# Zeros instead of ones in TensorE's filler matmuls, and 26 instead of 18 of them at the start

### What does this kernel compute?

```python
def _L0_xattn_ref(x, y, Wq, bq, Wk, bk, Wv, bv, Wo, bo):
    q = _split_heads(x @ Wq + bq)
    k = _split_heads(y @ Wk + bk)
    v = _split_heads(y @ Wv + bv)
    scores = jnp.einsum('bhqd,bhkd->bhqk', q, k) * scale
    weights = jax.nn.softmax(scores, axis=-1)
    out = jnp.einsum('bhqk,bhkd->bhqd', weights, v)
    out = out.transpose(0, 2, 1, 3).reshape(x.shape[0], x.shape[1], D_ATT)
    return out @ Wo + bo
...
x = x + _L0_xattn_ref(_layernorm(x, axis=-1), ctx_768, ...)
x = x + _L0_attn_ref(_layernorm(x, axis=-1), ...)   # cosine attention, then x + gelu(y @ W1 + b1) @ W2 + b2
x = x + _L0_ffn_ref(_layernorm(x, axis=-1), ...)    # relu(relu(x @ w1 + b1) @ w2 + b2) of the expert with the highest logit
```

### What was edited?

The filler matmuls multiply a tile of zeros, which GpSimd writes ahead of the ones; the first fill waits for that memset. WARM_UP goes from 9 to 13 calls (18 to 26 MATMUL instructions); the other fills keep their numbers. The ones are still used by the product that spreads the experts' indices, which now has a wait for them. To free a semaphore for the new memset, the steps of the division in the cosine attention share one, with counts of two instead of one each.

```diff
--- before.py
+++ after.py
@@ -24,7 +24,7 @@
 DVE_PIECES = 4, 6, 8, 10, 12
 HALF = slice(0, D // 2), slice(D // 2, D)
 TILE_ORDER = 0, 2, 1, 3
-WARM_UP, KEEP_WARM = 9, 11
+WARM_UP, KEEP_WARM = 13, 11
 EPS, COS_EPS = 1e-5, 1e-6
 SCALE = float(DH) ** -0.5
 
@@ -113,7 +113,7 @@
         b1 = cl[:, B_B1:B_B1 + 16]
         rw = cl[:, B_RW:].rearrange("p (k e) -> p k e", k=KD)
 
-        ones = sb("ones", P)
+        ones, zeros = sb("ones", P), sb("zeros", P)
         st, mv, rstd, pw = sb("bn_sums", 12), sb("bn_mean_var", 2), sb("rstd", 2), sb("minus_half", 1)
         nmx, sums, rs = sb("minus_max", HP), sb("exp_sums", HP), sb("exp_recips", HP)
         rden = sb("recip_denominators", NH)
@@ -131,10 +131,10 @@
         UP = bank[1:5]
 
         names = """cst_in col_in row_in x_in wq_in wo_in wqk_in e2_in out_done
-          minus_half_ok ones_ok ln_st ln_mv ln_eps ln_pow ln_out xT_mm xT_ok xb_ok
+          minus_half_ok ones_ok zeros_ok ln_st ln_mv ln_eps ln_pow ln_out xT_mm xT_ok xb_ok
           wk_hi wk_lo wv_hi wv_lo y0_hi y0_lo y1_hi y1_lo wo_hi wo_lo wV_hi wV_lo wO_hi wO_lo w2_hi w2_lo w2_lo_dve ex_hi ex_lo_dve ex_lo_pool
           q_mm q_ok kv_mm k_act k_dve v_act v_dve s_mm nmx_ok exp_ok rs_ok norm_ok tr_mm pT_act pT_dve pv_mm aT_hi aT_lo
-          o_mm x1_ok xb2_ok t_mm fT_act fT_dve yT_hi yT_lo qk_mm th_ok q_rows k_rows C_lo bd_ok v2_mm v2_ones v2_ok a_mm abs_ok sin_ok a_ok nd_mm den_ok rec_ok hN_ok
+          o_mm x1_ok xb2_ok t_mm fT_act fT_dve yT_hi yT_lo qk_mm th_ok q_rows k_rows C_lo bd_ok v2_mm v2_ones v2_ok a_mm abs_ok sin_ok a_ok nd_mm den_ok hN_ok
           hT_mm hT_hi hT_lo wo2_mm z2_ok base_ok up_mm gelu_ok hid_hi hid_lo dn_mm x2_ok
           lg_mm lg_ok top_ok topi_ok id_ok di_ok idx_mm oneh_ok route_ok eup_mm sel_act sel_dve hsT_mm hsT_hi hsT_lo hid_ok edn_mm fin_ok xT_hi xT_hi2 xT_lo""".split()
         names += [f"{n}_in{k}" for n, c in (("wk", KC), ("wv", KC), ("y0", KC), ("y1", KC), ("wV", 2), ("wO", 2), ("w1", MLP_G),
@@ -278,6 +278,7 @@
                 low_pieces(ex[j][:, 1], ex_raw[j], ex[j][:, 0], "ex_lo_pool", 1 if j < 4 else 2)
 
             g.memset(pw[:], -0.5).then_inc(S["minus_half_ok"], 1)
+            g.memset(zeros[:], 0.0).then_inc(S["zeros_ok"], 1)
             g.memset(ones[:], 1.0).then_inc(S["ones_ok"], 1)
             pool.wait_ge(S["minus_half_ok"], 1)
             power(0)
@@ -680,9 +681,9 @@
             def divide(gq):
                 dve.wait_ge(S["nd_mm"], gq + 1)
                 d.tensor_scalar(rd4[:, gq], nd[:, gq, :, VD], COS_EPS, None, ALU.add).then_inc(S["den_ok"], 1)
-                dve.wait_ge(S["den_ok"], gq + 1)
-                d.reciprocal(rd4[:, gq], rd4[:, gq]).then_inc(S["rec_ok"], 1)
-                dve.wait_ge(S["rec_ok"], gq + 1)
+                dve.wait_ge(S["den_ok"], 2 * gq + 1)
+                d.reciprocal(rd4[:, gq], rd4[:, gq]).then_inc(S["den_ok"], 1)
+                dve.wait_ge(S["den_ok"], 2 * gq + 2)
                 d.tensor_tensor(hg4[:, gq], nd[:, gq, :, 0:VD], rd4[:, gq].unsqueeze(2).to_broadcast([P, 4, VD]), ALU.mult).then_inc(S["hN_ok"], 1)
 
             def cos_heads_low(gq):
@@ -838,7 +839,7 @@
 
 
                 for _ in range(n):
-                    mm(bank[b][:, 0:P], ones[:], ones[:], start=True, stop=True)
+                    mm(bank[b][:, 0:P], zeros[:], zeros[:], start=True, stop=True)
 
             def first_keys(k, between=None):
                 for n in range(HG):
@@ -938,7 +939,7 @@
                         ins.then_inc(S["o_mm"], 1)
 
 
-            pe.wait_ge(S["ones_ok"], 1)
+            pe.wait_ge(S["zeros_ok"], 1)
             keep_warm(WARM_UP, 7)
             first_keys(0)
             first_keys(1)
@@ -1108,6 +1109,7 @@
                 ins.then_inc(S["edn_mm"], 1)
 
             expert_up(0)
+            pe.wait_ge(S["ones_ok"], 1)
             pe.wait_ge(S["di_ok"], 1)
             mm(bank[0][:, 0:P], ones[:], didx, start=True, stop=True).then_inc(S["idx_mm"], 1)
             expert_up(1)
```

### Where does the old version spend its time?

How to read it: one execution, slowest core, us unless ns; L and a number is a source line. 1 busy time by engine, 2 the same in 40 slices (tenths; PEclk the granted TensorE clock), 3 DMA queues, 4 the chain that set the end, 5 groups by cost and what they waited for, 6 DMA issues and landing times.

```text
span 177.4 us, 3154 instructions; the slowest of 8 cores (173.0 to 177.4 us)
## 1 busy us (share of the span) xinstructions
PE 166.5 (94%) x1256; PEld 136.8 (77%) x1256; DVE 104.6 (59%) x215; ACT 96.3 (54%) x149; POOL 124.3 (70%) x90
## 2 busy tenths in 40 slices
PE   7299989999999999899998999999899999999993
PEld 7278947688766889776897989978768788878881
DVE  0281777262667545677967296126857799966801
ACT  2340716499399741699615859566195676750000
POOL 0001795659999994103997895994299999999950
PEclk9969999999999999999999999999999999999999
DMA  4999999700566706991066499999993798000001
GB/s 122 237 313 306 349 338 314 260 2 18 222 238 157 318 7 214 356 312 68 9 249 236 131 356 301 334 323 340 340 321 164 264 351 332 0 0 0 4 0 59
DMA packets 7118, 36.68 MB, mean 207 GB/s; under 512 B 800, under 2 KB 1312, under 8 KB 3264
## 3 DMA queue, kind: packets, MB, share of 16 engines
q1 hardware_dynamic: 6672, 35.70, 59.9%
q10 hardware_dynamic: 432, 0.79, 1.7%
HBM read 36.22 MB, written 0.26 MB: 206 GB/s over the span
## 4 chain that ended last, share of the span: by engine, by line
PE 72%; DVE 9%; DMA 6%; POOL 6%; ACT 5%; issue 1%; DVEq 0%
PE psum L820 13%; PE psum L1091 12%; PE psum L822 11%; PE psum L821 11%; POOL split_arena L242 6%; PE psum L1048 4%; PE psum L899 4%; DVE split_arena L510 4%; DMA plain_arena<-ctxT 4%; DMA plain_arena<-E 3%; PE psum L913 3%; PE psum L887 2%; PE psum L848 2%; PE psum L853 2%; PE psum L854 2%; ACT plain_arena L473 1%
## 5 line engine op out<-in xcount | busy, mean ns | idle before, releaser
L242 POOL TENSOR_TENSOR split_arena<-plain_arena,split_arena 128x512 fp32r<-128x512 f32 (+1 forms) x57 | 102.1, 1824 | 18.9 <-DVE plain_arena L670 10.9
L510 DVE TENSOR_TENSOR split_arena<-plain_arena,split_arena 128x512 fp32r<-128x512 f32 (+2 forms) x24 | 34.5, 1466 | 22.6 <-ACT split_arena L476 11.2
L820 PE MATMUL psum<-split_arena 128*128 128x512 f32 (+1 forms) x120 | 45.4, 378 | 1.0 <-DVE split_arena L510 0.8
L822 PE MATMUL psum<-split_arena 128*128 128x512 f32 (+1 forms) x120 | 43.4, 362 | 0.0
L821 PE MATMUL psum<-split_arena 128*128 128x512 f32 (+1 forms) x120 | 43.4, 361 | 0.0
L458 ACT CAST split_arena<-plain_arena 128x2048 fp32r<-128x2048 f32 x16 | 30.5, 1909 | 11.1 <-PE psum L822 5.3
L820 PEld LDWEIGHTS psum<-split_arena 128*128 128x128 f32 x120 | 22.6, 188 | 9.0 <-issue 3.2
L822 PEld LDWEIGHTS psum<-split_arena 128*128 128x128 f32 x120 | 22.6, 188 | 3.6
L821 PEld LDWEIGHTS psum<-split_arena 128*128 128x128 f32 x120 | 22.7, 189 | 3.0
L1091 PE MATMUL psum<-split_arena 128*128 128x512 f32 x96 | 23.2, 394 | 0.0
L1091 PEld LDWEIGHTS psum<-split_arena 128*128 128x128 f32 x96 | 17.7, 188 | 4.3 <-issue 0.8
(11 more groups left out here) (121 smaller groups left out, 192.4 us busy)
## 6 DMA issues: line engine op xcount, KB each, us to landing
plain_arena<-E SPq DMA_DIRECT2D x16, 1024.0 KB, 8.0
plain_arena<-W SPq DMA_DIRECT2D x8, 1024.0 KB, 7.3
plain_arena<-WO SPq DMA_DIRECT2D x2, 1024.0 KB, 10.5
plain_arena<-WV SPq DMA_DIRECT2D x2, 1024.0 KB, 9.5
plain_arena<-ctxT SPq DMA_DIRECT2D x6, 256.0 KB, 10.1
plain_arena<-Wq SPq DMA_DIRECT2D x1, 1024.0 KB, 10.9
plain_arena<-Wo SPq DMA_DIRECT2D x1, 1024.0 KB, 13.2
plain_arena<-Wk ACTq DMA_DIRECT2D x3, 256.0 KB, 7.4
```

The costliest lines, as they stand in the source:

```text
L242: return g.tensor_tensor(dst, src, hi.bitcast(F32), ALU.subtract)
L510: return d.tensor_tensor(dst, src, hi.bitcast(F32), ALU.subtract)
L820: mm(dst, w[1], m[0], start=first, stop=False)
L822: return mm(dst, w[0], m[0], start=False, stop=last)
```

### What were the times without the change?

| | |
|---|---|
| median of 3 runs | 178.93 us (178.81 to 194.82) |
| the profiled execution | 179.28 us, span 177.4 us (core 5, the slowest) |
| spans of cores 0 to 7 | 176.8, 173.2, 173.0, 175.4, 174.4, 177.4, 177.1, 174.0 us |
| mean granted TensorE clock of cores 0 to 7 | 0.987, 1.000, 1.000, 0.990, 0.998, 0.990, 0.999, 1.000 |
| TensorE busy, core 5 | 166.5 us (94%) |
| VectorE, ScalarE, GpSimd busy, core 5 | 104.6, 96.3, 124.3 us |
| filler matmuls, core 5 | 76, 11.1 us busy |

### What did the forecast say?

The prediction took the start to wait for first input, with TensorE on slowest core 5 idle 3.18 us and its clock dropping. Half of a 1.8 us saving counted: 178.9 - 0.9 = 178.0 us, range 175.9 to 180.2.

### Faster or slower?

Run time went up by 8.9%.

| | before | after |
|---|---|---|
| executions, us | 178.81, 178.93, 193.97, 194.82 | 194.75, 194.84, 194.86, 195.37 |
| profiled execution, us | 179.28 | 194.75 |
| spans of the cores in it, us | 173.0 to 177.4 | 191.7 to 192.9 |
| mean granted clock of the cores in it | 0.987 to 1.000 | 0.837 to 0.844 |

The ratio is 1.089, with a 95% interval of 1.086 to 1.092, against the two executions of before near 179 us. The other two executions of before, at 193.97 and 194.82 us, took as long as those after the change, so the ratio compares the short times of before with a kernel that had none.

A forecast was written before the change was run, and what follows sets the result against it.

The forecast's parts named there:

- The longer fill closes the idle time and keeps the first keys at the full clock: Kernel start, core 5: 26 matmuls end at about 7.0 us, idle before the keys shrinks from 3.18 to about 1.3 us.
- The clock kept up saves nine times 0.20 us: First key products, core 5, 8.36 to 12.12 us: nine at the low level save 0.20 us each, 1.8 us, likely.
- This saves about 0.9 us at the end: Kernel end: about half of the 1.8 us counts, as later work waits for other transfers and VectorE.
- The early cores start their keys later and it costs nothing: Core 1's keys, at 5.38 us, start up to 1.7 us later; it ends at 173.2 us, core 5 at 177.4 us.
- I count nothing for zeros instead of ones: Filler matmuls: multiplying zeros instead of ones changes nothing in a matmul's own length, 0 us.
- The strongest way to a slower time: Start and three later waits: zeros don't count as work, low level costs 1 to 1.8 us each, some 184 us.

### Why was the prediction wrong?

**The main cause.** The time rose from 178.9 to 194.9 us because the granted TensorE clock was cut to 0.81 from about 12 us to about 175 us of the span. All 8 cores of the profiled execution had it. Steps between neighbouring 512-column products went from 0.23 to 0.26 us, and TensorE's busy time went from 166.5 to 186.1 us, 1.1 us of it in the longer fill. TensorE's idle time shrank by some 4 us meanwhile, 2.3 us of it ahead of the first keys, and the span of the slowest core grew by 15.5 us.

**What makes the cut likelier is the data of the filler matmuls.** The change was run again, with variants of it, on another chip, one that holds the cut to near the end of the kernel. A pair of cores (0 and 1, 2 and 3, and so on) counts as cut when its mean clock is below 0.9. With 26 matmuls of zeros 20 of 32 pairs were cut, with 26 of ones 4 of 24, with 18 of zeros 7 of 24, and with 18 of ones, as before, 18 of 88. With 26 matmuls of numbers that change from column to column, no pair of 24 was cut. By executions it was 8 of 8 with zeros and 0 of 6 with the changing numbers, in kernels that differ in one memset that became two and in the count of a wait. Chance does that once in 3,003 times (8 of 8 and 0 of 6 among 14). The pairs of one execution need not be independent, so zeros and ones are better compared by the cut pairs in each execution: with 26 matmuls of zeros the eight executions had 1, 1, 2, 2, 3, 3, 4 and 4 of their four pairs cut, with 26 of ones the six had 0, 0, 1, 1, 1 and 1. That the length of the fill matters too, when it is zeros, rests on less: 8 of 8 against 4 of 6 executions. The data changed in all four fills, but it is the first that counts: in the trace of the change the cut begins between 10 and 14 us on the eight cores, and the second fill comes at 73 us on the slowest of them.

**Point by point.**

- *The longer fill closes the idle time and keeps the first keys at the full clock.* Right in direction, in part by luck. In the profiled execution of the slowest core the idle time was 0.91 us instead of 3.18, and the keys went in steps of 0.23 us. But the fill was longer by 1.11 us (4.17 to 5.28) and not by the forecast 1.9: it ended at 6.3 us instead of 7.0, as the last 8 matmuls took 0.14 us each and not 0.23. The other 1.2 us came from input that was there earlier, on another core than before (keys at 7.20 and 8.36 us). Where the input was late, the fill did not suffice: in the kernel with changing numbers one core waited another 2.27 us behind its 26 matmuls and began its keys at the low level.
- *The clock kept up saves nine times 0.20 us.* Eight of the nine products went at the low level on the slowest core; the ninth starts at 11.89 us, 0.23 us ahead of the next. That makes 1.6 us, not 1.8.
- *This saves about 0.9 us at the end.* Right in direction, and hidden by the cut. With ones in the longer fill and no pair cut the kernel took 176.6 and 176.8 us, with changing numbers 177.4 us in the median, against a median of 179.0 us (178.1 to 179.9) for the kernel before without a cut. That is 1.6 to 2.3 us, about twice the forecast.
- *The early cores start their keys later and it costs nothing.* Right. With the whole change the cores without a cut still had spans of 172 to 175 us.
- *I count nothing for zeros instead of ones.* This is the step that failed. It looked only at the length of a fill matmul. What the fill multiplies changed the clock of the work behind it: 194.5 us in the median with 26 matmuls of zeros, 177.4 us with 26 of changing numbers, 17 us where the sum had 0.
- *The strongest way to a slower time: products of zeros don't count as work, so each stretch behind a fill goes at the low level, some 184 us.* The direction and the culprit (the zeros) were right and the mechanism wrong. The zeros held the clock up: after them the keys ran at 1.00. The loss is a third value, 0.81, that comes 4 to 8 us after the first keys begin and lasts some 160 us, not four stretches at 0.50.

**What was in the profile before.** One of the three times shown with it was 194.82 us, and the prediction says nothing of it. By its size it was the cut, though the clocks of that execution are not on record. On the second chip 12 of 22 executions of the kernel before had at least one cut pair, at 194 to 195 us. So the change did not create the loss of 16 us; it turned a loss in about half of the executions into one in all twelve that were seen (the four of the measured result, eight later). The ratio of 1.089 measures the size of the cut.

**What the cut is.** In the profiled execution of the change repeated on the second chip, cores 0 and 1 had a mean clock of 0.842 and spans near 192 us, and cores 2 to 7 had 0.999 to 1.000 and 172 to 175 us. The Trainium skill (TensorE: Matmul & The Clock Gate, section "Seeing it yourself") describes a peak-current limit at 13/16 of the clock, which takes the whole die within about 5 to 20 us of the third core's dense work, holds while the load lasts, and isn't tripped by operands that are all zero or all one. The level of 0.81 here agrees with that page, and the onset 4 to 8 us after the first keys is at the short end of its range. Three things differ, and the measurement decides: the cut took pairs of cores, not dies; with all 8 cores at the same dense work it did not come at all in 10 of 22 executions of the kernel before; and it let go at 172 to 176 us with TensorE still fully busy. The page's operands are those of the work that loads the chip; zeros in a fill ahead of that work made the cut likelier.

**Argued, not shown.** The order of zeros, ones and changing numbers fits a cut that answers to a jump of the load, if products of zeros load the engine least and real data at the full clock follow at once. It would also fit that 18 matmuls do less, since several cores then stand idle before their keys and begin them at the low level, as core 5 did before with a clock of 0.50 from 10 to 11 us. No run here measured a current, and none changed the jump with the data held fixed. Why one pair is cut and its neighbour isn't also stays open. The two kernels that differ most, zeros and changing numbers with 26, ran in different groups; the kernel before had 9 of 44 pairs cut in both groups, so a drift of the chip between them is unlikely, not excluded. Whether the whole change costs anything on a chip that cuts only for 4 to 15 us at a time wasn't tried; zeros alone and the longer fill alone cost nothing there (181.3 and 181.1 us, before 181.5 us).

### What carries over to other kernels?

When matmuls keep TensorE's clock up ahead of dense work on all cores, what they multiply can matter: on one chip numbers that change from column to column gave 176.9 to 178.5 us in six executions, and zeros 194.0 to 195.0 us in eight, with the same matmuls. When one time of a few lies 9% above the rest, look at its clocks before passing over it: it may be what the change makes common. And count executions, not only their median, when the times fall into two groups.

### What did the runs show of the hardware?

- There is a third granted clock beside 0.50 and 1.00. It reads 0.81, with 0.26 us between 512-column products instead of 0.23 and 0.43. The step grew by some 15%, less than the 23% by which it would grow if it followed the granted clock; why is open.
- It acts on pairs of cores. In none of the executions whose clocks are on record did a pair have one core near 0.84 and the other near 1.00. In the profiled execution of the change the cut lasted 160.4 us on both cores of the first pair, 163.7 us on all four of the next two, and 164.0 us on both of the last.
- How long it holds differed between two chips. On one it lasted some 160 us in the trace, and 12 of 22 executions of the kernel before had it, with mean clocks near 0.84. On the other every profiled execution had it twice on every core, for 4 to 15 us at a time, and the mean clocks of the kernel before were 0.956 to 0.993 at 181.5 us.
- The low level cost less than the cut. The first stretch at 0.50 cost the slowest core some 2 us, an estimate from 179.0 us for the kernel before and 176.6 to 177.4 us for the longer fills, all without a cut; the cut cost 15.5 us.
